# A shifted-window transformer block: two strips as one unit, and x loaded in window order

## The diff under test

Two strips at the same place of neighbouring images become one unit: 64 pairs in place of 128 strips, and rounds over pairs. The 64 channels of the two images share one tile of 128 x 392, so steps on this part act once on 392 columns instead of twice on 196. Each engine's list and the table ORDER are new. x is loaded into window order by the transfers themselves, which are cut into runs of 7 columns (28 bytes), and of 4 and 3 in the last window; the two copies on GpSimd are gone. The buffer of x is now read by the transposes and by the shortcut addition.

```diff
-STRIPS = B * ROWS
+PAIRS = B * ROWS // 2
+PAIR_LOADS, PAIR_MOVES = 16 * 44, 16 * 16
...
-        xa = [sb(f"xa{i}", [CA, WS, W]) for i in range(2)]
-        xb = [sb(f"xb{i}", [128, WS, HALFW]) for i in range(2)]
-        xw_a = [sb(f"xw_a{i}", [CA, T]) for i in range(2)]
-        xw_b = [sb(f"xw_b{i}", [128, TH]) for i in range(2)]
+        xw_a = [[sb(f"xw_a{i}{j}", [CA, T]) for j in range(2)] for i in range(2)]
+        xw_b = [sb(f"xw_b{i}", [128, T]) for i in range(2)]
...
+            def load(s):
+                for image, tile, at, rows in parts(x, xw_a[s % 2], xw_b[s % 2], s):
+                    wins = tile.rearrange("p (w r c) -> p r w c", r=WS, c=WS)
+                    for r in range(rows):
+                        sp.dma_start(wins[:, at + r, 0:NW - 1], image[:, r, SHIFT:SHIFT + W - WS]
+                                     .rearrange("p (w c) -> p w c", c=WS)).then_inc(x_loaded[s % 2], 16)
+                    sp.dma_start(wins[:, at:at + rows, NW - 1, 0:WS - SHIFT],
+                                 image[:, :, W - (WS - SHIFT):W]).then_inc(x_loaded[s % 2], 16)
+                    sp.dma_start(wins[:, at:at + rows, NW - 1, WS - SHIFT:WS],
+                                 image[:, :, 0:SHIFT]).then_inc(x_loaded[s % 2], 16)
...
+            load(0)
+            for s in range(PAIRS + 2):
+                if s + 1 < PAIRS:
+                    if s >= 1:
+                        sp.wait_ge(xt_full, 4 * s)
+                        sp.wait_ge(x_added, 3 * s)
+                    load(s + 1)
+                if s >= 2:
+                    sp.wait_ge(out_ready, 3 * (s - 2) + 3)
+                    store(s - 2)
...
+            def to_tokens_1(t, g, slot):
+                to_tokens("xt", t, g, xw_a[slot], xw_b[slot], xt_full, x_loaded[slot],
+                          loads(t, slot))
...
-            def to_windows(t, slot):
-                pool.wait_ge(x_loaded[slot], 80 * t + 160 - 80 * slot)
...
-                    pool.tensor_copy(xw[:, :].rearrange("p (w r c) -> p w r c", w=nw, c=WS),
-                                     xs[:, :, :].rearrange("p r (w c) -> p w r c", c=WS)
-                                     ).then_inc(xw_ready, 1)
```

GpSimd's new list ends each round with the shortcut addition; TensorE's new list, cut to the steps around the new x:

```diff
+                if has(u):
+                    subtract_max(u, 4)
+                if has(m):
+                    hidden_lo(m, 3)
+                if has(u):
+                    subtract_max(u, 5)
+                    shortcut(u, 0, other)
+                    shortcut(u, 1, other)
+                    normalise(u, 3)
+                    shortcut(u, 2, other)
+                    normalise(u, 4)
+                    normalise(u, 5)
...
+                if has(m):
+                    scores(m, 5)
+                if has(r):
+                    hidden(r, 0)
...
+                if has(m):
+                    attend(m, 6)
+                    attend(m, 7)
+                if has(t):
+                    to_tokens_1(t, 0, slot)
+                if has(u):
+                    values(u, 2)
...
+                if has(u):
+                    scores(u, 4)
```

More of the change, by code:

```diff
@@ L120, in swin_block @@
[L120 to L126, removed]
+        row_max, row_sum = sb("row_max", [128, 2 * PH, NW]), sb("row_sum", [128, 2 * PH, NW])
@@ new lines, in swin_block @@
+        x1_b = [sb(f"x1_b{i}", [128, T]) for i in range(2)]
+        stats2, mv2 = sb("stats2", [128, 2 * NPAIR, 6]), sb("mv2", [128, 2 * NPAIR, 2])
+        var2, rstd2, shift2 = sb("var2", [128, 8]), sb("rstd2", [128, 8]), sb("shift2", [128, 8])
+        x2_tok = sb("x2_tok", [128, NPAIR, 2 * C])
+        x2a_hi = [sb(f"x2a_hi{i}", [CA, T], f16) for i in range(2)]
+        x2a_lo = [sb(f"x2a_lo{i}", [CA, T], f16) for i in range(2)]
+        x23 = [sb(f"x23_{i}", [128, T], f16) for i in range(2)]
@@ L267, in has, with loads, side @@
         def has(s):
-            return not isinstance(s, int) or 0 <= s < STRIPS
+            return not isinstance(s, int) or 0 <= s < PAIRS
+        def loads(s, slot):
+            return PAIR_LOADS // 2 * (s - slot) + PAIR_LOADS
+        def side(par):
+            return slice(CB * par, CB * par + CB)
         block = ctx.enter_context(nc.Block())
@@ L274, in _ @@
         def _(sp):
[L275 to L312, removed]
-                pair_of_strips(i * B + (B - 2), (i, B - 4), None if final else (i + 1, 0))
-            load(0, 0, 0)
-            load(0, 1, 1)
-            row_of_strips(0)
@@ L318, in _, with parts @@
-            with sp.Fori(1, ROWS - 2) as i:
-                row_of_strips(i)
-            row_of_strips(ROWS - 2)
-            row_of_strips(ROWS - 1)
-            pair_of_strips(STRIPS, (ROWS - 1, B - 2), None)
-            for slot in range(2):
-                sp.wait_ge(out_stored[slot], 160 * (STRIPS // 2))
+            def parts(tensor, a, b_, s):
+                i, b = s // (B // 2), s % (B // 2) * 2
+                for par in range(2):
+                    for row, rows, at in ((WS * i + SHIFT, 4, 0),
+                                          (0 if i == ROWS - 1 else WS * i + (SHIFT + 4), 3, 4)):
+                        for c0, c1, tile in ((0, CA, a[par][:, :]), (CA, C, b_[side(par), :])):
+                            yield (tensor[b + par, c0:c1, row * W:(row + rows) * W].rearrange(
+                                "c (r w) -> c r w", w=W), tile, at, rows)
@@ new lines, in store @@
+            def store(s):
+                for image, tile, at, rows in parts(
+                        out, [a[:, :, :].rearrange("p r w -> p (r w)") for a in out_a],
+                        out_b[:, :, :].rearrange("p r w -> p (r w)"), s):
+                    rolled = tile.rearrange("p (r w) -> p r w", w=W)[:, at:at + rows]
+                    sp.dma_start(image[:, :, SHIFT:W], rolled[:, :, 0:CUT]).then_inc(out_stored, 16)
+                    sp.dma_start(image[:, :, 0:SHIFT], rolled[:, :, CUT:W]).then_inc(out_stored, 16)
@@ L349, in weights_still_64 @@
                                             (wb_hi, three), (wb_lo, three))):
-                    for half in range(2):
-                        last = nc.tensor.matmul(dst[CB * half:CB * half + CB], w[:, cols], a[half],
+                    for par in range(2):
+                        last = nc.tensor.matmul(dst[side(par)], w[:, cols], a[par],
                                                 start=n == 0, stop=n == 4)
@@ new lines, in queries_keys_45, with values @@
+            def queries_keys_45(t, i):
+                pe.wait_ge(xn_hi, 4 * t + 4)
+                pe.wait_ge(xn_lo, 4 * t + 4)
+                wait_bank("ql", i, t, known=(xn_hi, xn_lo))
+                hi, lo, three = ([in_order(a[par]) for par in range(2)]
+                                 for a in (xna_hi, xna_lo, xn3))
+                weights_still_64(halves(bank("ql", i)[:, 0:T]), hi, lo, three, (OQ45, OK45)[i]
+                                 ).then_inc(ql_full, 1)
+            def values(t, i):
+                par = i // 2
+                pe.wait_ge(xn_hi, 4 * t + 3 + par)
+                pe.wait_ge(xn_lo, 4 * t + 3 + par)
+                wait_bank("v", i, t)
+                for g in (i % 2 * 2, i % 2 * 2 + 1):
+                    last = weights_moving(bank("v", i)[:, (g % 2) * C:(g % 2 + 1) * C],
+                                          xna_hi[par][:, g], xna_lo[par][:, g], xn3[par][:, g],
+                                          OV, C)
+                last.then_inc(v_full, 1)
@@ new lines, in window_scores @@
+            def window_scores(n, w, product):
+                par, p = TURN[n]
+                tiles, at = [a[par] for a in (q_hi, q_lo, k_hi, k_lo)], CB * p
+                if p == PH - 1:
+                    tiles, at = (q45_hi, q45_lo, k45_hi, k45_lo), CB * par
+                win = slice(N * w, N * w + N)
+                qh, ql, kh, kl = tiles
+                lhs, rhs = ((qh, kh), (qh, kl), (ql, kh))[product]
+                for head in range(2):
+                    r = slice(at + HD * head, at + HD * head + HD)
+                    last = nc.tensor.matmul(bank("s", n)[NP * head:NP * head + N, win],
+                                            lhs[r, win], rhs[r, win], start=product == 0,
+                                            stop=product == 2, skip_group_check=True)
+                return last
@@ new lines, in scores @@
+            def scores(t, i):
+                first, second = ((0, 1), (2, 3), (4, 5))[i // 2]
+                if i % 2 == 0:
+                    if i == 2:
+                        pe.wait_ge(ql_hi, 2 * t + 2)
+                        pe.wait_ge(ql_lo, 2 * t + 2)
+                    pe.wait_ge(qk_hi, 4 * t + (2 if i == 0 else 4))
+                    pe.wait_ge(qk_lo, 4 * t + (2 if i == 0 else 4))
+                    wait_bank("s", first, t)
+                    wait_bank("s", second, t)
+                    alone(pe, passed_pe)
+                for w in range(NPAIR * (i % 2), NPAIR * (i % 2) + NPAIR):
+                    for product in range(3):
```

(327 more changed lines are left out.)

843 lines of the change are left out of this document (377 added, 466 removed), and 17 rows, old and new, of the table ORDER.

## The program it belongs to

```python
x = jnp.transpose(x, (0, 2, 3, 1)); shortcut = x
xs = jnp.roll(_ln(x, norm1_g, norm1_b), (-SHIFT, -SHIFT), axis=(1, 2))
xw = xs.reshape(B, H//WS, WS, W//WS, WS, C).transpose(0, 1, 3, 2, 4, 5).reshape(-1, N, C)
qkv = (xw @ qkv_w.T + qkv_b).reshape(-1, N, 3, HEADS, HD)
attn = jnp.einsum('bnhd,bmhd->bhnm', q * SCALE, k) + rpb[None]     # + mask of the shift
out = jnp.einsum('bhnm,bmhd->bnhd', softmax(attn), v).reshape(-1, N, C)
x = shortcut + roll_back(out @ proj_w.T + proj_b)
h = jax.nn.gelu(_ln(x, norm2_g, norm2_b) @ fc1_w.T + fc1_b, approximate=False)
x = x + h @ fc2_w.T + fc2_b                                        # back to 16 x 192 x 56 x 56
```

## The kernel as it stood

| | value |
|---|---|
| median of the timed runs | 3325.91 us |
| the profiled execution, its span | 3336.34 us, 3334.6 us |
| TensorE busy | 3043.9 us, 91% |
| VectorE busy | 2680.7 us, 80% |
| ScalarE busy | 2350.4 us, 70% |
| GpSimd busy | 1944.9 us, 58% |
| mean granted TensorE clock | 0.99 of full speed |
| chain that ended last | PE 48%, DVE 24%, POOL 15%, issue 8%, ACT 4% |
| one GpSimd subtraction of maxima, normalisation or addition, 128 x 392 | 837 to 844 ns |
| GpSimd copies to window order, per strip | 869 + 359 ns |
| ScalarE table load, 2 per strip | 1283 ns |

### Its profile

One profiled execution on the slowest core, in us unless ns is written; L12 is line 12 of the kernel. 1 busy time (PEld: TensorE's weight loads), 2 busy tenths in 40 slices (PEclk: granted clock), 3 DMA queues, 4 the chain that ended last, 5 costly groups with the idle time before them and its releaser, 6 DMA issues.

```text
span 3334.6 us, 154729 instructions
## 1 busy us (share of the span) xinstructions
PE 3043.9 (91%) x60592; PEld 2116.8 (63%) x60592; DVE 2680.7 (80%) x7717; ACT 2350.4 (70%) x5123; POOL 1944.9 (58%) x2953
## 2 busy tenths in 40 slices
PE   3899999999999999999999999999999999999997
PEld 3566666666666666666666666666666666666665
DVE  4787888887888888888878888888888888888885
ACT  2677767776767776776777677777677767767774
POOL 1465566565656656665655665666565566556654
PEclk9999999999999999999999999999999999999999
DMA  2121221221222122121212212212222221222121
GB/s 46 16 28 25 28 28 25 28 28 25 26 28 27 25 27 28 25 28 25 28 25 28 28 25 28 28 25 28 27 26 26 27 28 24 28 26 27 25 28 17
DMA packets 848648, 89.20 MB, mean 27 GB/s; under 512 B 846704, under 2 KB 847536, under 8 KB 847984
## 3 DMA queue, kind: packets, MB, share of 16 engines
q1 hardware_dynamic: 843776, 77.23, 19.2%
q10 hardware_dynamic: 4208, 2.48, 0.3%
HBM read 41.01 MB, written 38.54 MB: 24 GB/s over the span
## 4 chain that ended last, share of the span: by engine, by line
PE 48%; DVE 24%; POOL 15%; issue 8%; ACT 4%; ACTq 1%; DVEq 0%; DMA 0%; POOLq 0%
PE ps L330 26%; PE ps L351 6%; PE ps L472 6%; POOL rstd L1061 6%; PE ps L494 5%; POOL logits L1111 5%; DVE stats L839 4%; DVE x L898 3%; POOL h_lo L1105 3%; DVE row_sum L938 3%; ACT expd L734 2%; DVE logits L926 2%; DVE x_a L966 2%; DVE row_max L933 2%; DVE v_lo_sb L917 2%
## 5 line engine op out<-in xcount | busy, mean ns | idle before, releaser
L727 ACT ACTIVATE gelu<-ps,bias 128x392 f32<-128x392 f32 x768 | 451.7, 588 | 673.7 <-PE ps L330 666.0
L1105 POOL TENSOR_TENSOR h_lo<-gelu,h_hi 128x392 f16<-128x392 f32 x384 | 356.8, 929 | 911.8 <-DVE h_hi L956 911.5
L1111 POOL TENSOR_TENSOR logits<-logits,row_max 128x392 f32<-128x392 f32 x384 | 318.0, 842 | 213.8 <-DVE row_max L933 213.8
L864 DVE TENSOR_TENSOR pt_lo_sb<-ps,pt_hi_sb 128x294 f16<-128x294 f32 x512 | 224.8, 460 | 234.8 <-ACT pt_hi_sb L661 230.9
L1118 POOL TENSOR_TENSOR probs<-expd,row_inv 128x392 f32<-128x392 f32 x384 | 318.5, 844 | 126.4 <-DVE row_inv L943 126.4
L1061 POOL TENSOR_TENSOR rstd<-var,power_sb 98x4 f32<-98x4 f32 x256 | 345.2, 1348 | 20.0
L740 ACT ACT_TABLE_LOAD x256 | 328.4, 1283 | 25.7 <-issue 21.3
L330 PE MATMUL ps<-x2a_hi,wa_hi 128*128 128x392 f16 x768 | 258.2, 336 | 78.0 <-DVE x L898 75.8
L839 DVE BATCH_NORM_STATS2 stats<-ps 98x6 f32<-98x192 f32 x1024 | 316.3, 349 | 12.9 <-PE ps L375 12.8
L956 DVE CAST h_hi<-gelu 128x392 f16<-128x392 f32 x768 | 262.7, 356 | 24.5 <-ACT gelu L727 19.4
L539 PE MATMUL ps<-h_hi,w_hi 128*128 128x392 f16 x768 | 251.9, 328 | 19.3 <-POOL h_lo L1105 14.8
(11 more groups left out here) (170 smaller groups left out, 10600.2 us busy)
## 6 DMA issues: line engine op xcount, KB each, us to landing
xa<-in_x SPq DMA_DIRECT2D x128, 106.0 KB
out_dram<-out_a SPq DMA_DIRECT2D x128, 106.0 KB
xa<-in_x SPq DMA_DIRECT2D x128, 79.5 KB
out_dram<-out_a SPq DMA_DIRECT2D x128, 79.5 KB
xb<-in_x SPq DMA_DIRECT2D x128, 28.0 KB
out_dram<-out_b SPq DMA_DIRECT2D x128, 28.0 KB
xb<-in_x SPq DMA_DIRECT2D x128, 25.0 KB
out_dram<-out_b SPq DMA_DIRECT2D x128, 25.0 KB
```

Source lines behind the costliest of these rows:

```text
L727: act.activation(gelu[:, j, :], bank("f1", j)[:, 0:T], ACT.Gelu, bias=bias[:, BF1 + j:BF1 + j + 1], scale=1.0 / W_SCALE).then_inc(gelu_don ...
L1105: pool.tensor_tensor(h_lo[:, j, :], gelu[:, j, :], h_hi[:, j, :], ALU.subtract).then_inc(h_odd, 1)
L1111: pool.tensor_tensor(rows, rows, row_max[:, p, :].unsqueeze(2) .to_broadcast([128, NW, N]), ALU.subtract).then_inc(s_shifted, 1)
```

## Forecast, written ahead of the run

TensorE, 91% busy, was taken to bound the kernel before; after, a loop through the load: 18 + 17 + 25 us makes 60 us a pair, 64 times, plus some 70 us of filling and draining: 3910 us, range 3450 to 4400.

## On the chip

The edit cost 45.5% of the run time.

The changed kernel takes 4843.82 us (median of 4 runs, 4830.77 to 4844.66) against 3325.44 us before: the comparison of the runs gives 1.455 times, 95% interval 1.452 to 1.458. That is 75.7 us for each of the 64 pairs, where two strips took 52.

What follows compares the result with a forecast made beforehand.

Steps and rivals of the forecast that it cites:

- a loop of 60 us a pair: Per pair: TensorE work after x arrives, the way to the last shortcut addition, then the next load; 60 us, 64 times.
- Doubling 196 columns to 392 removes no streaming on TensorE: TensorE matmuls already run at streaming time, so a pair still needs about 42 us of TensorE, as two strips do.
- the pair without anything new: A pair on TensorE with fewer drains and waits and no added load cost: 46 to 48 us, about 3050 us in all.
- filling and draining: Time added once to the 64 rounds of the kernel, some 70 us.
- The queue's share: Share of the load queue, claimed to rise from 19.2% to about 43% with 29,568 packets a pair, which would fit.
- The load stands in a loop with the shortcut addition that frees its buffer: The load of x waits for GpSimd's shortcut additions on the pair before last, so TensorE waits for x; 60 us a pair.
- 18 us of TensorE after x arrives: First part of the round on TensorE, from the arrival of x: 18 us.
- 17 us to the last addition: Next part of the round, up to GpSimd's last shortcut addition, which frees the buffer of x: 17 us.
- 25 us of load: Last part of the round: 44 issues at 0.50 to 0.69 us, 22 to 30 us, plus about 2 us landing; taken as 25.
- the sum of the loop: 18 us of TensorE, 17 us to the last addition and 25 us of load, together 60 us a pair.

## Afterwards

### Why the prediction was on the right side and too small

The main cause of the measured slowdown is a closed loop through the queue that issues the transfers: with two buffers for x, the 16 stores of a finished output and then the 44 loads of the next x are issued one after the other, 41.3 us a pair, and TensorE runs out of work 25 us before the new x is there. It waited 1503 us for x in all. With a third buffer and the load issued one pair earlier, nothing else altered, the kernel took 3221.86 us instead of 4843.82 us.

Forecast were 3910 us, slower, from a loop of 60 us a pair; measured are 4844 us and 75 us. The side was no luck, since a loop through the load does make TensorE wait, but it is not quite the loop that was forecast. Step by step:

- *Doubling 196 columns to 392 removes no streaming on TensorE, and the pair without anything new would take 46 to 48 us, 3050 us in all.* The first part held within 4%: TensorE was busy for 3044 us before and for 2920 us with the third buffer, where it does not wait for x. There a round took 48.3 us on average (59 rounds between the first block of stores, at 192.77 us, and the last, at 3041.38), just over the forecast. 64 such rounds are 3090 us of the profiled execution's 3208 us, so filling and draining took about 118 us, and 70 us had been allowed.
- *The queue's share would rise to about 43% and fit.* It fits: 35.6% with the third buffer. The 43% counted 29,568 packets a pair, and the trace has 30,528, since 16 more go with each of the 60 issues. It also took the time per packet of before (19.2% of 16 engines' 3334.6 us over 843,776 packets, 12.1 ns); in the changed kernel the mean packet took 9.3 ns (23.5% of 16 times 4842.1 us over 1,953,792).
- *The load stands in a loop with the shortcut addition that frees its buffer: 18 us of TensorE after x arrives, 17 us to the last addition, 25 us of load.* The loop exists, but it was summed too short. The load took 30.0 us of issuing and 1.6 us until x was used, not 25: the issues did not overlap and came 0.68 us apart, close to the upper end of the range that the start of the kernel before gave (22 to 30 us), and the sum took the lower part of it. From the first use of x to the last addition (2489.35, the row below) were 39.0 us, not 35; in the median of the rounds 39.1 us, of which 21.6 us, not 18, went by until the end of TensorE's round. With the third buffer, without the wait and at a granted clock of 0.99, the whole way took 36.7 us in the median. So about 2.3 us come with the wait (TensorE starts again at half its clock and the other engines have run dry; no run puts the two apart), and 1.7 us were missing even without it. These two terms alone make the loop 71 us; with the stores moved behind the load, where this loop is the only one left, the round measured 70.7 us and the kernel 4557.4 us.
- *Not in the forecast at all: the stores.* The queue takes its list in order, and the pair's 16 stores, which wait for the finished output, stand in front of the next 44 loads. That closes a second loop: 32.2 us from x to the output, 11.4 us of stores, 30.0 us of loads, 1.6 us of landing, 75.2 us. It beats the first one by 4.5 us a pair, 286 us in the whole kernel.

The last addition of that round on GpSimd (start, length):

```profile
2488.40 0.95 POOL L1252 TENSOR_TENSOR x_b<-xw_b,b_proj_sb 128x392 f32<-128x392 f32 x1
```

So the step that failed is the sum of the loop: 7 us a pair too little for the load, 4 us for the way to the last addition, and nothing for the stores in front, which cost 4.5 us. That is 15 us a pair; 64 times 15 are 960 us, and the forecast was 934 us too low.

The half clock is seen in the matmuls of the values. Timeline of TensorE in the changed kernel, right after its wait and 18 us later (start, length):

```profile
2451.06 0.37 PE L346 MATMUL ps<-wa_hi,xna_hi 128*128 128x192 f16 x1
2451.22 0.37 PE L346 MATMUL ps<-wa_lo,xna_hi 128*128 128x192 f16 x1
...
2469.57 0.25 PE L346 MATMUL ps<-wa_hi,xna_hi 128*128 128x192 f16 x1
2469.65 0.24 PE L346 MATMUL ps<-wa_lo,xna_hi 128*128 128x192 f16 x1
```

The granted clock of these stretches (busy us of each engine, granted clock, DMA share, GB/s):

```profile
2450.00:2456.00 6.00, 5.61 (x27) 4.04 (x27) 2.71 (x6) 1.29 (x3) 0.00 (x0) 0.55 0.00 0
2456.00:2460.00 4.00, 4.00 (x124) 2.96 (x122) 3.42 (x9) 1.06 (x1) 0.93 (x1) 1.00 0.02 4
```

Starts lie 0.16 us apart at first and 0.08 us later: the lower of the two levels, 1.2 GHz (granted 0.50), after 25 us without work, then 2.4 GHz (granted 1.00). Over the kernel this shows as 140 us more busy time (3060.7 against 2920.4 with the third buffer). It is a consequence of the wait: 1503 us of waiting and these 140 us come to 1643 us, and the third buffer gave back 1622 us.

That the transfer of short runs was the cost is refuted: with rows of 196 bytes in place of runs of 28, and the same 44 loads, the time only fell to 4654.69 us. With those long runs and 24 loads in place of 44 it fell to 4007.25 us. The Trainium skill, "DMA: Bandwidth & Descriptors", section "Specifications", gives 512 bytes as the least transfer for full rate. All runs of x here are below it, before and after, so no run here shows what longer ones would give; the transfer engines were only 0.29 to 0.55 busy while TensorE waited.

### What to carry to other kernels

Count the issues of a transfer, not only its bytes and packets: 44 loads at 0.68 us are 30 us, and two buffers left a gap of only some 11 us (an estimate: the round of 48.3 us with the third buffer less the 36.7 us from x to the addition that frees a buffer). Follow the order of the issuing queue as carefully as that of an engine: a store that waits for the end of a pair made every load behind it wait as well. Before a finer cut of a load is judged, give it one more buffer and issue it one unit earlier: here that alone turned 1.455 times the time into 0.97.

### What the runs showed that was not expected

An issue depends little on what it moves. A row load of 64 partitions took a median of 630 ns and one of 128 partitions, with twice the packets, 563 ns; with a seventh of the packets, in runs of 196 bytes, the latter still took 432 ns. Single issues took up to 2.2 us. Leaving out an issue was worth 0.51 us even where all the data packets stayed. The Trainium skill, "Trainium Kernel Development and Optimization", section "Key Constraints", says that issuing from several engines saves only the sequencer's issue time. Here that time was the one on the loop; no run issued from a second engine, so what it would give is open.

A packet of the changed kernel, four in five of them loads of 28 bytes and less, took 9.3 ns of a transfer engine on average against 12.1 ns before, where the longest run was 212 bytes. So 2.3 times as many packets raised the engines' work by less than that: with the third buffer 35.6% of 3208 us against 19.2% of 3335 us, or 1.78 times.
